# The transposition of a generated table moves from TensorE to transposing transfers, in a two-stage residual kernel

## The edit

The f32 in-table in `gen` is split into f16 halves straight from SBUF into a new tile `in_wide`; each half is then turned in two blocks of 128 x 128 by transposing transfers that SyncE issues (`turn_in`, four a channel) into `in_tab`. The two f32 transposes on TensorE are gone. Splits and transfers run two channels ahead, and `in_tab`, `out_tab` and `turn_tab` become rings of four. `K_STEP` goes from 4 to 5.

```diff
--- before.py
+++ after.py
@@ -77,6 +77,7 @@
     NX = 8
     NS = 4
     NT = 4
+    NG = 4
     AHEAD = 2
 
     with ExitStack() as ctx:
@@ -164,9 +165,10 @@
         toep = sb("toep", [P, NT, 2, CHUNK], F16)
         gen = sb("gen", [P, 2, 2, CHUNK], F32)
         gen_t = sb("gen_t", [P, 2, CHUNK], F32)
-        out_tab = sb("out_tab", [P, 2, 2, CHUNK], F16)
-        in_tab = sb("in_tab", [P, 2, 2, PER, P], F16)
-        turn_tab = sb("turn_tab", [P, 2, 2, P], F16)
+        out_tab = sb("out_tab", [P, NG, 2, CHUNK], F16)
+        in_wide = sb("in_wide", [P, 2, 2, CHUNK], F16)
+        in_tab = sb("in_tab", [P, NG, 2, PER, P], F16)
+        turn_tab = sb("turn_tab", [P, NG, 2, P], F16)
         state = sb("state", [P, CHUNKS - 1, 2, B], F16)
 
         u_hi = xs[:, 0, :, :].rearrange("p s (k b) -> p s k b", b=P)
@@ -228,7 +230,7 @@
         mask_ready = sem("mask_ready")
         gen_parts = sem("gen_parts")
         gen_made = sem("gen_made")
-        gen_turned = sem("gen_turned")
+        in_loaded = [sem(f"in_loaded{n}") for n in range(NG)]
         in_hi_done = sem("in_hi_done")
         in_split = sem("in_split")
         out_hi_done = sem("out_hi_done")
@@ -239,6 +241,7 @@
         state_split = sem("state_split")
         act_passed = sem("act_passed")
         pool_passed = sem("pool_passed")
+        sp_passed = sem("sp_passed")
         dve_passed = sem("dve_passed")
         tmp_done = sem("tmp_done")
 
@@ -263,8 +266,6 @@
 
             at = 0 if c < 2 else B
             return psum[:, 6 if c == 0 else 7, at:at + B]
-
-        in_bank = psum[:, 6, 0:CHUNK]
 
         mask = iota_t[:]
 
@@ -283,7 +284,7 @@
 
         STEPS = PAIRS // NX
         TRIG_STEP = 1
-        K_STEP = 4
+        K_STEP = 5
         SPLIT_STEP = 6
         SHARE_STEP = 5
         CSTEPS = H // NX
@@ -410,9 +411,20 @@
             def store_out(h, slot):
                 sp.dma_start(out[:, bass.ds(h, 1), :].rearrange("b a t -> (b a) t"), xt[:, slot, :]).then_inc(out_stored[slot], 16)
 
+            def turn_in(i, s):
+
+                sp.wait_ge(in_split, i * NX + s + 1)
+                sp.sem_inc(sp_passed, 1)
+                for half in range(2):
+                    for b in range(PER):
+                        sp.dma_start_transpose(in_tab[:, s % NG, half, b, :],
+                                               in_wide[:, s % 2, half, b * P:(b + 1) * P]).then_inc(in_loaded[s % NG], 16)
+
             def stage2_step(i, first, last):
                 for s in range(NX):
                     h = i * NX + s
+                    if not (last and s + 2 >= NX):
+                        turn_in(i + (s + 2) // NX, (s + 2) % NX)
                     sp.wait_ge(out_ready, 2 * h + 2)
                     store_out(h, s)
                     if not (last and s > 0) and not (first and s == 0):
@@ -426,6 +438,8 @@
                 sp.wait_ge(x1_stored[s], 32 * STEPS)
             for s in range(NX):
                 load_channel(s, s)
+                if s < 2:
+                    turn_in(0, s)
             stage2_step(0, True, False)
             with sp.Fori(1, CSTEPS - 1) as i:
                 stage2_step(i, False, False)
@@ -641,7 +655,7 @@
                 far = lambda t: t[:, bass.ds(h, 1), :, :].rearrange("p a w x -> p (a w) x").unsqueeze(3).to_broadcast(shape)
                 square = lambda t: t.rearrange("p w (x y) -> p w x y", y=TB)
                 if not (first and s < 2):
-                    pool.wait_ge(gen_turned, h - 1)
+                    pool.wait_ge(in_split, h - 1)
                     pool.wait_ge(out_split, h - 1)
                 if not (first and s == 0):
                     pool.wait_ge(gen_made, h)
@@ -649,15 +663,15 @@
                 mul(square(gen_t[:]), far(far_v), near(near_s)).then_inc(gen_parts, 1)
                 pool.wait_ge(gen_parts, h + 1)
                 add(gen[:, at], gen[:, at], gen_t[:]).then_inc(gen_made, 1)
-                if not (first and s < 2):
-                    pool.wait_ge(conv_done, h - 1)
+                if not (first and s < NG):
+                    pool.wait_ge(conv_done, h - NG + 1)
                 pool.sem_inc(pool_passed, 1)
-                mul(turn_tab[:, at].rearrange("p f (k n) -> p (f k) n", n=N),
+                mul(turn_tab[:, s % NG].rearrange("p f (k n) -> p (f k) n", n=N),
                     turn_hl[:, bass.ds(h, 1)].rearrange("p a f k -> p (a f k)").unsqueeze(2).to_broadcast([P, 4, N]),
                     ident2[:].unsqueeze(1).to_broadcast([P, 4, N])).then_inc(turn_made, 1)
                 pool.wait_ge(gen_made, h + 1)
                 pool.sem_inc(pool_passed, 1)
-                scaled(out_tab[:, at, 0, :], gen[:, at, 0, :], C_SCALE).then_inc(out_hi_done, 1)
+                scaled(out_tab[:, s % NG, 0, :], gen[:, at, 0, :], C_SCALE).then_inc(out_hi_done, 1)
 
             for s in range(NX):
                 make_tables(0, s, True)
@@ -739,10 +753,12 @@
                 nc.scalar.activation(u_hi[:, s % 2, q * (NB // 2):(q + 1) * (NB // 2), :].rearrange("p k b -> p (k b)"),
                                      turn_bank(q), ACT.Copy, scale=SCALE).then_inc(u_hi_done, 1)
 
-            def split_in(i, s):
+            def split_in(i, s, first):
                 h = i * NX + s
-                act.wait_ge(gen_turned, h + 1)
-                nc.scalar.activation(in_tab[:, s % 2, 0].rearrange("p k m -> p (k m)"), in_bank, ACT.Copy,
+                act.wait_ge(gen_made, h + 1)
+                if not (first and s < 2):
+                    act.wait_ge(in_loaded[(s - 2) % NG], 64 * (i * (NX // NG) + (s - 2) // NG + 1))
+                nc.scalar.activation(in_wide[:, s % 2, 0, :], gen[:, s % 2, 1, :], ACT.Copy,
                                      scale=SCALE).then_inc(in_hi_done, 1)
 
             def split_state(h, c):
@@ -767,16 +783,17 @@
                     if more:
                         split_u(i + over, slot, 0)
                     split_state(h, 1)
-                    if more:
-                        split_in(i + over, slot)
+                    if not (last and s + 2 >= NX):
+                        split_in(i + (s + 2) // NX, (s + 2) % NX, first and s + 2 < NX)
                     if begun:
                         unscale(h - 1, s - 1, 0)
                     if more:
                         split_u(i + over, slot, 1)
                     split_state(h, 2)
 
+            for s in range(2):
+                split_in(0, s, True)
             split_u(0, 0, 0)
-            split_in(0, 0)
             split_u(0, 0, 1)
             step2(0, True, False)
             with act.Fori(1, CSTEPS - 1) as i:
@@ -941,16 +958,16 @@
             def split_in(i, s):
                 h = i * NX + s
                 dve.wait_ge(in_hi_done, h + 1)
-                V.scalar_tensor_tensor(out=in_tab[:, s % 2, 1].rearrange("p k m -> p (k m)"), in0=in_bank, scalar=SCALE,
-                                       in1=in_tab[:, s % 2, 0].rearrange("p k m -> p (k m)"),
-                                       op0=ALU.mult, op1=ALU.subtract).then_inc(in_split, 1)
+                dve.sem_inc(dve_passed, 1)
+                V.scalar_tensor_tensor(out=in_wide[:, s % 2, 1, :], in0=gen[:, s % 2, 1, :], scalar=SCALE,
+                                       in1=in_wide[:, s % 2, 0, :], op0=ALU.mult, op1=ALU.subtract).then_inc(in_split, 1)
 
             def split_out(i, s):
                 h = i * NX + s
                 dve.wait_ge(out_hi_done, h + 1)
                 dve.sem_inc(dve_passed, 1)
-                V.scalar_tensor_tensor(out=out_tab[:, s % 2, 1, :], in0=gen[:, s % 2, 0, :], scalar=C_SCALE,
-                                       in1=out_tab[:, s % 2, 0, :], op0=ALU.mult, op1=ALU.subtract).then_inc(out_split, 1)
+                V.scalar_tensor_tensor(out=out_tab[:, s % NG, 1, :], in0=gen[:, s % 2, 0, :], scalar=C_SCALE,
+                                       in1=out_tab[:, s % NG, 0, :], op0=ALU.mult, op1=ALU.subtract).then_inc(out_split, 1)
 
             def split_state(h, c):
                 dve.wait_ge(state_hi_done, 3 * h + c + 1)
@@ -976,8 +993,8 @@
                     if more:
                         split_u(i + over, slot, 0)
                     split_state(h, 1)
-                    if more:
-                        split_in(i + over, slot)
+                    if not (last and s + 2 >= NX):
+                        split_in(i + (s + 2) // NX, (s + 2) % NX)
                     if begun:
                         finish(h - 1, s - 1, 1)
                     if more:
@@ -985,13 +1002,14 @@
                     split_state(h, 2)
                     if begun:
                         finish(h - 1, s - 1, 0)
-                    if more:
-                        split_out(i + over, slot)
-
+                    if not (last and s + 2 >= NX):
+                        split_out(i + (s + 2) // NX, (s + 2) % NX)
+
+            for s in range(2):
+                split_in(0, s)
+                split_out(0, s)
             split_u(0, 0, 0)
```

(19 more changed lines are left out.)

## What the kernel has to compute

```python
# x: (128, 64, 1024) float32; A, C, log_dt, D: parameters of 64 channels with 64 modes each
xm = x * cmask[:, :, None]
h = gelu(einsum('bct,bch->bht', xm, W_sess[session_ids]) + b_sess[session_ids][:, :, None])
x = x + (einsum('bht,hs->bst', h, W2) + b2[None, :, None]) * tmask[:, None, :]

# K[h, l] = 2 Re sum_n Ct[h, n] exp(dtA[h, n] * l), l < 1024
kf = rfft(K, n=2 * 1024); uf = rfft(x, n=2 * 1024)
y = irfft(uf * kf[None], n=2 * 1024)[..., :1024] + x * D[:, None]
out = x + y * mask[:, None, :]
```

## The kernel as it stood

| what | value |
|---|---|
| time, median of 3 runs | 632.08 us (631.45 to 634.68) |
| the profiled execution: time, span | 631.36 us, 629.5 us |
| TensorE (PE) matmul busy | 571.8 us, 91% |
| VectorE (DVE) busy | 438.7 us, 70% |
| GpSimd (POOL) busy | 423.7 us, 67% |
| ScalarE (ACT) busy | 401.1 us, 64% |
| queue of SyncE's transfers, share of 16 DMA engines | 77.0% |
| mean granted TensorE clock | 0.977 |
| chain of work that ended last, PE's share | 66% |

### One profiled run, no edit

One profiled execution on the slowest core, in us unless ns is written; L12 is line 12 of the kernel. 1 busy time (PEld: TensorE's weight loads), 2 busy tenths in 40 slices (PEclk: granted clock), 3 DMA queues, 4 the chain that ended last, 5 costly groups with the idle time before them and its releaser, 6 DMA issues.

```text
span 629.5 us, 17072 instructions
## 1 busy us (share of the span) xinstructions
PE 571.8 (91%) x5702; PEld 404.4 (64%) x5703; DVE 438.7 (70%) x748; ACT 401.1 (64%) x704; POOL 423.7 (67%) x498
## 2 busy tenths in 40 slices
PE   1896999966978999749999999999999999999996
PEld 0232332313322333249999999999999999999995
DVE  5484788853798787536777777777777777777774
ACT  3798998874967778426555555556665555555563
POOL 2847999999770000027888888888888888888880
PEclk9997999997999999969999999999999999999999
DMA  5696989993799997884787777778888777777853
GB/s 164 207 297 197 301 262 325 279 322 113 210 314 298 318 313 256 252 327 121 212 216 219 222 217 212 215 223 220 227 224 213 220 212 218 217 212 212 226 128 136
DMA packets 63782, 146.03 MB, mean 232 GB/s; under 512 B 9336, under 2 KB 30976, under 8 KB 63744
## 3 DMA queue, kind: packets, MB, share of 16 engines
q1 hardware_dynamic: 62816, 145.19, 77.0%
q10 hardware_dynamic: 928, 0.36, 0.2%
HBM read 76.16 MB, written 67.27 MB: 228 GB/s over the span
## 4 chain that ended last, share of the span: by engine, by line
PE 66%; POOL 15%; DMA 8%; SPq 4%; DVE 2%; issue 2%; ACT 2%; ACTq 1%; DVEq 0%; POOLq 0%
PE psum L1140 20%; PE psum L1117 10%; PE psum L1149 10%; PE psum L1092 9%; PE psum L1050 6%; PE psum L1038 4%; PE psum L1122 3%; POOL outer L459 3%; DMA x_scratch<-xt 3%; DMA xt<-in_x_dram 2%; PE psum L1099 2%; SPq L317 2%; DVE xt L881 1%; DMA ex<-in_L_cond_log_dt_dram 1%; SPq L332 1%
## 5 line engine op out<-in xcount | busy, mean ns | idle before, releaser
L1140 PE MATMUL psum<-toep,xs 128*128 128x256 f16 (+1 forms) x1536 | 158.0, 246 | 0.0
L698 ACT ACTIVATE hid<-psum,bias_all 128x1024 f32<-128x1024 f32 x128 | 135.4, 1108 | 32.5 <-PE psum L1040 32.3
L750 ACT ACTIVATE state<-psum 128x128 f16<-128x128 f32 x192 | 53.2, 277 | 143.2 <-PE psum L1117 128.7
L1140 PEld LDWEIGHTS psum<-toep,xs 128*128 128x128 f16 x1536 | 131.4, 98 | 10.1
L459 POOL TENSOR_TENSOR gen<-far_u,near_c 128x512 f32 (+1 forms) x64 | 68.7, 1074 | 99.4 <-issue 94.4
L1050 PE MATMUL psum<-hid,w_sb 128*64 128x512 f32 x512 | 125.1, 606 | 8.5 <-DVE xt L881 4.0
L881 DVE SCALAR_TENSOR_TENSOR xt<-psum,b_col,xt 128x1024 f32<-128x1024 f32 x64 | 82.1, 1283 | 69.9 <-PE psum L1050 69.7
L936 DVE SCALAR_TENSOR_TENSOR xs<-psum,xs 128x512 f16<-128x512 f32 x128 | 88.4, 691 | 53.9 <-ACT xs L739 53.9
L1038 PE MATMUL psum<-xs,w_tab 64*128 64x512 f16 x384 | 97.6, 389 | 14.4 <-ACT hid L698 10.4
L1040 PE MATMUL psum<-xs,w_second 64*128 64x512 f16 x384 | 97.6, 389 | 0.0
L1117 PE MATMUL psum<-xs,in_tab 128*128 128x128 f16 x1152 | 96.0, 219 | 0.9 <-DVE in_tab L944 0.6
(11 more groups left out here) (153 smaller groups left out, 703.6 us busy)
## 6 DMA issues: line engine op xcount, KB each, us to landing
xt<-in_x_dram SPq DMA_DIRECT2D x64, 512.0 KB, 5.2
x_scratch<-xt SPq DMA_DIRECT2D x128, 256.0 KB, 4.0
xt<-x_scratch SPq DMA_DIRECT2D x64, 512.0 KB, 5.0
out_dram<-xt SPq DMA_DIRECT2D x64, 512.0 KB, 3.0
toep<-k_halves SPq DMA_DIRECT2D x64, 128.0 KB, 5.7
w_second<-w_tab SPq DMA_DIRECT2D x64, 32.0 KB, 4.7
ws_raw<-in_L_cond_W_sess_dram ACTq DMA_DIRECT2D x1, 256.0 KB, 6.8
cnt_i<-in__lenS_dram SPq DMA_DIRECT2D x1, 64.0 KB, 3.3
```

Of the source, the lines that this page charges most:

```text
L698: nc.scalar.activation(hid[:, s % 2, j, :], flat(hid_banks(s, j)), ACT.Gelu, bias=bias_all[:, bass.ds(2 * p + j, 1)], scale=UNSCALE).then_ ...
L1140: M(y[:, 0:CHUNK - b * P], u_halves[u][:, s % 2, PER * c + b, :], toep[:, s % NT, half, b * P:CHUNK], start=c % 2 == 0 and b == 0 and n == ...
```

## Measured

The kernel now needs 19.8% more time.

The changed kernel takes 759.08 us (median of 4 runs, 752.28 to 761.83) beside 633.38 us (631.45 to 634.90) for the kernel before: ratio 1.198, 95% interval 1.190 to 1.207. It is slower by a fifth. The profiled execution took 752.28 us, with a span of 750.4 us.

A forecast was written before the change was run, and what follows sets the result against it. It took TensorE to be the limit in stage 2: 632.1 - 14.1 (table transposes) - 5.4 (wait in stage 1) = 612.6 us, put at 614 us for crowded DMA engines, range 605 to 655.

The forecast's parts named there:

- 0.60 us for each of the four new issues: SyncE's queue in stage 2: each transposing transfer priced like the Toeplitz tile, 2.4 us more of 5.18 us a channel.
- the table is asked for over a channel ahead: Stage 2, the in-table's transfers: requested so early that latency alone is hidden; no time was added for it.
- 0.91 us of all 16 engines free: DMA engines in stage 2: 4.27 us used of a new step of 5.18 us a channel, the rest free.
- case for the slow side: Stage 2: small transposed pieces overfill DMA engines or SyncE's queue, 5.8 us a channel, 26 us more, 652 us; slower 0.30.
- The saving on TensorE: Stage 2: removing two table transposes saves 0.22 us a channel, 14.1 us over 64 channels, while TensorE stays the limit.
- The kernel products a step later: Stage 1: products moved later find GpSimd's parameters ready; of 8.6 us waited, 3.2 were made up, so 5.4 us gained.

## Review

### Why the prediction was wrong

It said 614 us, from 605 to 655, and faster with a chance of 0.64. Measured were 759.08 us beside 633.38, slower by a fifth. The profile had shown where the time would be saved; what the new transfers would cost had no row, and two assumptions stood in its place.

**The main cause is SyncE's queue.** The prediction said that SyncE, the engine that issues the transfers, had room, and took 0.60 us for each of the four new issues, from a plain transfer, 2.4 us a channel. For plain transfers that was right: four of them in place of the transposing ones held the queue for 2.42 us. A transposing transfer holds it for 1.23 us, so four take 4.9 us, and with the store, the load, the Toeplitz tile and what lies between them a channel needs 7.0 to 7.1 us of SyncE, where TensorE needs 5.3 once nothing holds it back. The kernel before took 5.41 us a channel from store to store. With 7.05 us, the middle of what SyncE needs, 64 channels give 64 x (7.05 - 5.41) = 105 us of the 128 us that stage 2 lost. The kernel before with four such transfers added, to a tile that nobody reads, took 744.89 us beside 630.85. The step that failed is the borrowing of a price: another kind of transfer is another price. It was wrong by a factor of two, and at 1.23 us each the four issues and the other three no longer fit in TensorE's period. The page "VectorE: DVE Perf Modes" of the Trainium skill, in its section on the three transpose paths, gives 1309 ns for a 128 x 128 bf16 transposition by DMA; the trace (f16) has 1.23 us of queue time and about 4.3 us until it lands, so that figure is near the first and far from the second. Four times that figure is 5.2 us a channel, as an estimate from that page of the Trainium skill, which would already have filled TensorE's period.

**The second cause is the place of the request in SyncE's order.** The prediction said that the table is asked for over a channel ahead, so that its latency is hidden. In VectorE's order it is: the halves of channel h + 3 are split while TensorE works on channel h + 1. But SyncE reads its program in order, and the request for the table of channel h + 3 stood behind the wait for the output of channel h, its store, a load and the Toeplitz tile. The output of channel h + 2 is finished only behind the first product of channel h + 3, because ScalarE and VectorE have their work for that product ahead of it in their order. So a store, the request behind it, the landing, that product and a later store closed a ring: 13.28 us for two channels, 6.64 us each, measured in the kernel with one transfer. It is hidden under the first cause while four transfers are issued, and shows as soon as the queue is lightened: with one transfer of 128 x 512 in place of four the kernel took 704.81 us, with four plain ones 708.96, with two transposing ones 701.49. Only with one transfer, requested ahead of that wait, did it take 622.35 us beside 632.67. The earlier request alone, with four transfers, took 749.73 us. Two bounds of nearly the same height, 7.05 and 6.64 us a channel, give such figures: removing the higher one gave 54 us (759.08 - 704.81), removing the lower one alone 9 us (759.08 - 749.73), removing both 137 us (759.08 - 622.35).

**The DMA engines were not the cause.** The prediction left 0.91 us of all 16 engines free a channel, and its case for the slow side was that the transfers would need 1.5. In the kernel with one early transfer the DMA share is 0.99 of 5.28 us, 5.23 us, against 4.27 us before: 0.96 us more a channel. In the changed kernel it is 0.68 of the 7.27 us from store to store in the same window, 4.94 us, so 0.67 us more. All the bytes just fit, and TensorE is busy for all of the window from 400 to 500 us in the kernel with one early transfer. That they fit is partly luck, since the prediction had no row for what they cost. The case for the slow side had named the queue as well, but priced its excess at 26 us where it came to over 100.

**The saving on TensorE was over-sized.** The prediction took 0.22 us a channel, 14.1 us in all, because the two transposes took that much of TensorE's line of work. In the kernel with one early transfer, where both bounds are gone, stage 2 took 621.0 - 270.10 = 350.9 us against 354.1 before, 3.2 us less, though uneven first channels are in that too (some stores up to 6.46 us apart). A channel in the steady part takes 5.28 to 5.36 us there, not 5.18. The transposes had also covered a latency. In that kernel (timeline, all engines):

```profile
601.80 0.33 PE L1133 MATMUL psum<-state,turn_tab 128*128 128x128 f16 x3
601.96 0.61 PE L1110 MATMUL psum<-ident,xt 128*128 128x128 f32 x4
...
602.41 0.66 PE L1151 MATMUL psum<-toep,xs 128*128 128x256 f16 x6
602.64 0.28 DVE L974 SCALAR_TENSOR_TENSOR state<-psum,state 128x128 f16<-128x128 f32 x1
...
603.07 0.49 PE L1128 MATMUL psum<-xs,in_tab 128*128 128x128 f16 x6
```

The next state product (603.07) needs VectorE's split of the state (602.64, until 602.92). In the kernel before, the step from the Toeplitz product to that state product took 454.73 - 454.24 = 0.49 us; here it takes 603.07 - 602.41 = 0.66 us. Of 0.22 us that went away, 0.17 came back there. In other channels of the same kernel 0.09 came back. That VectorE's split is what it waits for is read from the order of the timeline; no run took it away.

**The kernel products a step later were right in kind, and their size fits.** The prediction gave 5.4 us for moving them. In the changed kernel no wait of TensorE stands at the products, and stage 2 began 7.1 us earlier (first transposes at 268.32 us, not 275.45). In the six traces that have this step, stage 2 began 2.9 to 7.5 us earlier, 5.35 us in the kernel with one early transfer. That part was not run alone, so 5.4 us agrees with the traces but is not measured more closely than that.

What stays open: between 300 and 400 us the changed kernel ran slower than later (795 matmuls against 907 in the next 100 us). From store to store a channel took 8.33 us there and 7.27 us in the next 100 us; for 12 channels that is 13 of the 23 us that 105 us leave of the 128. In that stretch SyncE waited 8.8 us for outputs, and the four transposing issues of a channel, 4.93 us otherwise, took up to 6.45 us together. TensorE was idle 23% of the time and its granted clock was 0.86, a mean between the two levels of 1.2 and 2.4 GHz. Which of these came first was not tried.

### What to carry to other kernels

Before work moves from a full engine to transfers, count the issues on the queue that will carry them, by the price of that kind of transfer and not of the nearest one; if the price goes by the instruction, as it did here, merge them. Then walk through the issuing engine's program: a request stands behind every wait ahead of it, so a prefetch is as early as its place in that order, not as early as its data. And time taken from a full engine is gained only as far as no latency lay under it.

### What the runs showed of the hardware

- A transposing transfer from SBUF to SBUF held SyncE's queue for 1.23 us at 128 x 128 and 1.21 us at 128 x 512 (f16): four times the data for the same issue time. Landing took 4.3 us with four of 128 x 128 a channel and 5.7 us with one of 128 x 512 (medians; 4.7 us for the latter when it was requested earlier). A plain transfer of 128 x 128 held the queue for 2.42 / 4 = 0.60 us, a store or load of 512 KB for 0.35.
- With the DMA share at 0.99 over 100 us, TensorE was still busy for all of them (622.35 us for the whole kernel). There a full share alone did not make the transfers the limit.
- Four transposing transfers a channel cost 114 us (744.89 beside 630.85) although nothing waited for what they brought: they held back the transfers behind them in the same queue.
